# Projections behind the first attention: from plain fp32 products to three products of split operands

**Profiler page.** One profiled execution on the slowest core, in us unless ns is written; L12 is line 12 of the kernel. 1 busy time (PEld: TensorE's weight loads), 2 busy tenths in 40 slices (PEclk: granted clock), 3 DMA queues, 4 the chain that ended last, 5 costly groups with the idle time before them and its releaser, 6 DMA issues.

```text
span 1296.5 us, 20804 instructions
## 1 busy us (share of the span) xinstructions
PE 1192.3 (92%) x7400; PEld 682.4 (53%) x7400; DVE 743.9 (57%) x1173; ACT 501.4 (39%) x699; POOL 344.8 (27%) x201
## 2 busy tenths in 40 slices
PE   5685799999999999999999999999999999999988
PEld 4342245564555645565545645556455655556335
DVE  7666644558445773558535683557734684457812
ACT  1131244325532265224633256323643245322652
POOL 3283780092003800075000910047000830000000
PEclk9887679999999999999999999999999999999999
DMA  8989604382226704275134913267043732257024
GB/s 307 297 317 281 201 2 114 137 214 92 54 64 178 241 24 114 100 180 164 24 94 150 240 52 75 64 193 210 19 114 132 193 118 50 67 167 228 18 116 177
DMA packets 81057, 180.89 MB, mean 140 GB/s; under 512 B 14468, under 2 KB 54356, under 8 KB 71284
## 3 DMA queue, kind: packets, MB, share of 16 engines
q1 hardware_dynamic: 65104, 119.62, 33.2%
q10 hardware_dynamic: 14592, 55.86, 12.7%
q0 software_dynamic: 1280, 4.20, 0.9%
HBM read 106.41 MB, written 21.14 MB: 98 GB/s over the span
## 4 chain that ended last, share of the span: by engine, by line
PE 72%; DVE 8%; DMA 7%; POOL 5%; SPq 3%; issue 3%; ACT 2%; ACTq 0%; DVEq 0%; POOLq 0%
PE psum L1196 9%; PE psum L1147 8%; PE psum L967 8%; PE psum L1007 5%; PE psum L973 4%; PE psum L996 4%; PE psum L1009 4%; PE psum L1008 4%; PE psum L985 4%; PE psum L1101 4%; DVE max L868 4%; PE psum L1112 3%; PE psum L1183 3%; PE psum L1064 3%; SPq L425 3%
## 5 line engine op out<-in xcount | busy, mean ns | idle before, releaser
L868 DVE TENSOR_REDUCE max<-psum 128x1 f32<-128x512 f32 x512 | 326.2, 684 | 121.8 <-PE psum L1147 120.3
L705 ACT ACTIVATE probs<-psum 128x1024 f32<-128x1024 f32 x256 | 248.0, 1022 | 158.5 <-PE psum L1183 157.3
L1147 PE MATMUL psum<-k,q 52*128 52x512 f32 x512 | 198.1, 511 | 32.2 <-DMA k<-low 17.0
L555 POOL TENSOR_TENSOR h<-h_in,tap 128x1024 f32<-128x1024 f32 x7 | 13.3, 1897 | 611.9 <-DVE low L772 611.9
L1147 PEld LDWEIGHTS psum<-k,q 52*128 52x128 f32 x512 | 85.2, 194 | 160.3 <-DVE max L868 102.4
L1196 PE MATMUL psum<-probs,v 128*32 128x512 f32 x1024 | 140.7, 622 | 0.4 <-ACT probs L705 0.3
L1183 PE MATMUL psum<-q,k 54*128 54x512 f32 x512 | 113.8, 444 | 14.3 <-ACT probs L705 7.4
L565 POOL TENSOR_TENSOR h<-h,products 128x1024 f32<-128x1024 f32 x49 | 116.5, 2378 | 3.8
L1007 PE MATMUL psum<-stack 128*128 128x512 f32 x256 | 108.2, 423 | 0.0
L770 DVE CAST high<-low 128x1024 fp32r<-128x1024 f32 x32 | 24.9, 779 | 143.2 <-ACT low L586 115.4
L967 PE MATMUL psum<-h,qkv_w 128*128 128x256 f32 x448 | 103.5, 384 | 0.6 <-POOL h L565 0.6
(11 more groups left out here) (112 smaller groups left out, 1595.7 us busy)
## 6 DMA issues: line engine op xcount, KB each, us to landing
stack<-wd_sorted ACTq DMA_DIRECT2D x40, 1024.0 KB, 6.4
stack<-wd_sorted SPq DMA_DIRECT2D x24, 1024.0 KB, 6.9
stack<-high SPq DMA_DIRECT2D x128, 128.0 KB, 2.4
stack<-low SPq DMA_DIRECT2D x64, 128.0 KB, 2.4
q<-high SPq DMA_DIRECT2D x128, 64.0 KB, 4.0
k<-high SPq DMA_DIRECT2D x128, 64.0 KB, 4.1
h_in<-in_x_lanes SPq DMA_DIRECT2D x9, 512.0 KB, 4.0
x<-in_x_rows SPq DMA_DIRECT2D x8, 512.0 KB, 5.3
```

The source lines that it names most:

```text
L705: nc.scalar.activation(probs[:, u // 2 % 2, u % 2 * 2:u % 2 * 2 + 2, :], psum[:, 2 + u % 2 * 2:4 + u % 2 * 2, :], ACT.Exp)\
L868: nc.vector.reduce_max(max2[:, g, e, i, t:t + 1], psum[:, bank, :], AX_X).then_inc(S["s2_max"], 1)
L1147: nc.tensor.matmul(psum[:, banks[s], :], r(q2[rows, g, i, t * P:(t + 1) * P]), r(k2[rows, g, i, :]), start=True, stop=True).then_inc(S["s2 ...
```

**Old kernel.**

- time, median of 3 runs: 1304.34 us (1303.54 to 1305.98)
- profiled execution: its own time / its span: 1298.3 us / 1296.5 us
- granted TensorE clock, mean: 0.966
- PE busy: 1192.3 us (92%)
- VectorE busy: 743.9 us (57%)
- ScalarE busy: 501.4 us (39%)
- GpSimd busy: 344.8 us (27%)
- chain that ended last: PE 72%, VectorE 8%, DMA 7%, GpSimd 5%, SyncE's queue 3%
- chain, by line: L1101 / L1112: 4% / 3 to 4%
- DMA: 180.89 MB, mean 140 GB/s

**Task.**

```python
# first attention, 16 heads of 32, ALiBi and causal mask
h   = causal_depthwise_conv(x, taps=cond_2048) + b            # 8 taps
q, k, v = split(h @ qkv_w.T + qkv_b)
o1  = softmax(mask(q @ k.T / sqrt(32) + alibi)) @ v
x1  = x + o1 @ out_w.T + out_b
# second attention: x1 is read as 256 channels by 512 positions, 16 heads of 16
Q, K, V = (W @ x1 for W in (Wq, Wk, Wv))                      # each 256 x 512
y   = softmax(mask2(Q.T @ K / sqrt(16) + b0)) @ V
# gated feed-forward, 512 -> 2048 -> 512, weights interpolated from control points
out = x1 + (silu(y @ gate_w.T) * (y @ up_w.T)) @ down_w.T
```

**Patch.** In all batches but batch 0 each of the three projections is computed as three fp32r products, high x high, high x low and low x high, in place of one fp32 product. For this:

- The weights `out_w` and `w2` are split once, in batch 0: ScalarE makes the high parts, which go to DRAM, and VectorE leaves the low parts in place. Each later batch loads the high parts again, 1.0 MB and 0.8 MB, into parts of `q2` and `k2` that are then free; the constant rows that this overwrites are loaded again as well (`refixed`, `refixed2`).
- VectorE splits o1 behind the reciprocal. x1 is split by ScalarE (high) and VectorE (low).
- The query and key products are ordered by half of x1 first.
- Query and key results are split per tile, the high part on ScalarE.
- The mask rows of `k2` are issued ahead of x1's store for groups 0 and 1 and behind group 1's stack for groups 2 and 3.
- VectorE adds x1's halves ahead of the gated product of the feed-forward.

```diff
@@ TensorE
+            def three_terms(out, stat_h, stat_l, moving_h, moving_l, start, stop):
+                nc.tensor.matmul(out, r(stat_h), r(moving_h), start=start, stop=False, skip_group_check=True)
+                nc.tensor.matmul(out, r(stat_h), r(moving_l), start=False, stop=False, skip_group_check=True)
+                return nc.tensor.matmul(out, r(stat_l), r(moving_h), start=False, stop=stop, skip_group_check=True)
...
                 for t, c in PROJECTION:
                     if t == 0:
                         wait("o1_out", c + 1)
-                    last = nc.tensor.matmul(psum[:, t, :], o1[:, c, t * P:(t + 1) * P], out_w[:, c, :],
-                                            start=c == 0, stop=c == CT - 1, skip_group_check=True)
+                    rows = slice(t * P, (t + 1) * P)
+                    if first:
...
+                    else:
+                        last = three_terms(psum[:, t, :], o1_h[:, c, rows], o1_l[:, c, rows],
+                                           out_h[:, c, :], out_w[:, c, :], c == 0, c == CT - 1)
...
+                for t, i in product(range(LT), range(2)) if not first else ((0, 0), (1, 0), (0, 1), (1, 1)):
...
+                            last = three_terms(psum[:, banks[o], :], w2_h[:, i, t, rows], w2[:, i, t, rows],
+                                               x1_h[:, t, :], x1_l[:, t, :], t == 0, t == LT - 1)
...
                 for n in range(CT):
                     if n >= LT:
-                        wait("q2_out", n - LT + 1)
+                        wait("q2_low", n - LT + 1)
...
+                            last = three_terms(psum[:, V2_BANKS[n], 0:L], x1_h[:, t, rows], x1_l[:, t, rows],
+                                               w2_h[:, 2, t, :], w2[:, 2, t, :], t == 0, t == LT - 1)
@@ VectorE
+                    nc.vector.tensor_tensor(inv1[:], psum[:, 6 + g % 2, 0:L], inv1[:], ALU.mult)\
+                        .then_inc(S["o1_made"], 1)
+                    dve.wait_ge(S["o1_made"], fed(b, "o1_made", g + 1))
+                    nc.vector.tensor_copy(r(o1_h[:, g, :]), inv1[:]).then_inc(S["o1_high"], 1)
+                    dve.wait_ge(S["o1_high"], fed(b, "o1_high", g + 1))
+                    nc.vector.tensor_tensor(r(o1_l[:, g, :]), inv1[:], o1_h[:, g, :], ALU.subtract)\
                         .then_inc(S["o1_out"], 1)
...
-                if not first:
-                    gated(b, 0)
-                    rest(b, 0)
+                def x1_rest(t):
+                    dve.wait_ge(S["x1_high"], fed(b, "x1_high", t + 1))
+                    nc.vector.tensor_tensor(r(x1_l[:, t, :]), x1[:, t, :], x1_h[:, t, :], ALU.subtract)\
+                        .then_inc(S["x1_out"], 1)
+
                 wait("res_biased", 1)
                 for t in range(LT):
                     wait("proj_ready", t + 1)
                     nc.vector.tensor_tensor(x1[:, t, :], psum[:, t, :], x1[:, t, :], ALU.add)\
-                        .then_inc(S["x1_out"], 1)
+                        .then_inc(S["x1_out" if first else "x1_made"], 1)
+                    if t == LT - 1 and not first:
+                        gated(b, 0)
+                    if not first:
+                        x1_rest(t)
+                if not first:
+                    rest(b, 0)
 
                 wait("mask_loaded", 48)
-                wait("q2_out", LT)
-                split(b, 0, "high2", "low2")
+                for t in range(LT):
+                    cols = slice(t * D, (t + 1) * D)
+                    wait("q2_high", t + 1)
+                    nc.vector.scalar_tensor_tensor(out=low[:, cols], in0=psum[:, Q2_BANKS[t], :], scalar=SCALE2,
+                                                   in1=high[:, cols], op0=ALU.mult, op1=ALU.subtract)\
+                        .then_inc(S["q2_low"], 1)
                 for t in range(LT):
                     wait("k2_ready", t + 1)
                     nc.vector.tensor_tensor(low[:, (2 + t) * D:(3 + t) * D], psum[:, K2_BANKS[t], :], mask_row[:], ALU.mult)\
                         .then_inc(S["k2_out"], 1)
-                wait("k2_out", LT)
-                split(b, 1, "high2", "low2")
+                for t in range(LT):
+                    cols = slice((2 + t) * D, (3 + t) * D)
+                    wait("k2_high", t + 1)
+                    nc.vector.tensor_tensor(low[:, cols], low[:, cols], high[:, cols], ALU.subtract)\
+                        .then_inc(S["k2_low"], 1)
+                if first:
+                    wait("v2_ready", CT)
+                    for i, rest_flat in enumerate((out_flat, w2_flat)):
+                        dve.wait_ge(weights_high, i + 1)
+                        nc.vector.tensor_tensor(r(rest_flat), plain_flat[i], made_high[i], ALU.subtract)\
+                            .then_inc(weights_low, 1)
@@ ScalarE
+                    for t in range(LT):
+                        act.wait_ge(S["x1_made"], fed(b, "x1_made", t + 1))
+                        nc.scalar.activation(r(x1_h[:, t, :]), x1[:, t, :], ACT.Copy).then_inc(S["x1_high"], 1)
                     inter_rounded(b, 0)
                 for t in range(LT):
                     wait("q2_ready", t + 1)
-                    nc.scalar.activation(low[:, t * D:(t + 1) * D], psum[:, Q2_BANKS[t], :], ACT.Identity, scale=SCALE2)\
-                        .then_inc(S["q2_out"], 1)
+                    nc.scalar.activation(r(high[:, t * D:(t + 1) * D]), psum[:, Q2_BANKS[t], :], ACT.Copy, scale=SCALE2)\
+                        .then_inc(S["q2_high"], 1)
+                for t in range(LT):
+                    cols = slice((2 + t) * D, (3 + t) * D)
+                    wait("k2_out", t + 1)
+                    nc.scalar.activation(r(high[:, cols]), low[:, cols], ACT.Copy).then_inc(S["k2_high"], 1)
@@ SyncE
+                def mask_rows2(g):
+                    for e in range(2):
+                        for i, part in enumerate((aug_h, aug_f)):
+                            row = e * ROWS2 + ONE2 + 2 * i
+                            sp.dma_start(k2[row:row + 2, g:g + 2, :, :].rearrange("p g i n -> p (g i) n"),
+                                         part[:, None, :].broadcast_to([2, 4, D])).then_inc(S["aug_rows2" if g else "aug_rows"], 16)
...
                     for n in range(RING):
                         load_weights(b, n)
+                    wait("aug_low", 1)
+                    mask_rows2(0)
                 wait("x1_out", LT)
                 sp.dma_start(x1_dram[b], x1[:]).then_inc(S["x1_stored"], 16)
                 if not first:
                     wait("proj_ready", LT)
                     sp.dma_start(x_res, x1_dram[b - 1]).then_inc(S["xr_loaded"], 16)
+                    for e in range(2):
+                        row = e * ROWS2
+                        sp.dma_start(q2[row + ONE2:row + MAX2, 0:2, :, :].rearrange("p g i n -> p (g i n)"),
+                                     key_dram[2:6, 0:2 * 2 * D]).then_inc(S["refixed"], 16)
...
-                wait("aug_low", 1)
-                for e in range(2):
-                    for i, part in enumerate((aug_h, aug_f)):
-                        row = e * ROWS2 + ONE2 + 2 * i
-                        sp.dma_start(k2[row:row + 2, :, :, :].rearrange("p g i n -> p (g i) n"),
-                                     part[:, None, :].broadcast_to([2, NG * 2, D])).then_inc(S["aug_rows"], 16)
...
                 for g in range(NG):
+                    if g == 2:
+                        wait("v2_ready", CT)
+                        if not first:
...
+                        mask_rows2(2)
                     stacks2(g)
...
                 if not last:
+                    wait("t2_ready", 2 * 2 * CT)
+                    sp.dma_start(out_high_flat, high_out).then_inc(S["out_high"], 16)
                     stacks1(b + 1)
                     wait("conv_step", 2 * TAPS)
                     sp.dma_start(h_in[:, :, TAPS - 1:], x_lanes[b + 1]).then_inc(S["x_loaded"], 16)
+                    wait("t2_ready", NP)
+                    sp.dma_start(w2_high_flat, high_w2).then_inc(S["w2_high"], 16)
```

More of the change, by code:

```diff
@@ L2 @@
 from contextlib import ExitStack
+from itertools import product
 import concourse.bass as bass
@@ L166, in block_program @@
     key_dram = nc.dram_tensor("key_rows", (6, H1 * L), F32, kind="Internal").ap()
+    high_out = nc.dram_tensor("high_out", (P, CT * D), F32, kind="Internal").ap()
+    high_w2 = nc.dram_tensor("high_w2", (P, 3 * LT * L), F32, kind="Internal").ap()
     alibi_dram = nc.dram_tensor("alibi_rows", (4, H1 * L), F32, kind="Internal").ap()
@@ L178, in block_program @@
         qkv_w = sb("qkv_w", [P, CT, 3 * D])
+        with nc.sbuf_tensor("out_plain", [P, CT, D], F32) as out_plain, \
+                nc.sbuf_tensor("w2_plain", [P, 3, LT, L], F32) as w2_plain:
+            pass
         out_w = sb("out_w", [P, CT, D])
@@ L230, in block_program @@
         warm = sb("warm", [P, 1])
```

(101 more changed lines are left out.)

15 lines of the change are left out of this document (10 added, 5 removed).

**Forecast.** The span was taken as a TensorE chain, its weak spot per batch behind the first attention, where SyncE's twelve copy issues remain the bound. 1304.3 - 13 (seven batches) + 2 (batch 0) = 1293 us, between 1283 and 1302.

**Effect.** Faster: a run takes 1.0% less time than it did.

| | before | after |
|---|---|---|
| time, median of 6 runs | 1304.59 us (1300.14 to 1305.98) | 1290.59 us (1286.15 to 1293.92) |
| ratio | | 0.9898, 95% interval 0.9873 to 0.9922 |
| profiled execution: own time / span | 1298.3 / 1296.5 us | 1293.2 / 1291.4 us |
| granted TensorE clock, mean | 0.966 | 0.958 |
| PE busy | 1192.3 us | 1177.9 us |

What follows compares the result with a forecast made beforehand.

Steps and rivals of the forecast that it cites:

- A fp32 product of 512 columns is 0.86 us, three split passes 0.70: TensorE's projections behind the first attention: sixteen such products save 2.5 us, eight half-wide ones about 0.6, 3.1 us a batch.
- The o1 chain grows, the first half of the projection waits 0.9 us: VectorE before the output projection: a copy and subtraction add about 0.7 us for each of the last two groups.
- TensorE reaches the feed-forward's work behind the projections about 2.3 us earlier: TensorE behind the three projections: it reaches the gated feed about 2.3 us earlier in each batch using split products.
- Query copies start 1.2 us earlier, and their four issues may lose up to another 1 us: SyncE's stack chain: mask rows no longer precede query copies; issues of 4.00 us may shrink if that was mask-row backlog.
- The twelve issues remain the bound: SyncE's stack copies before the second attention: they still bound it, its scores starting 1.3 to 2.3 us earlier, likeliest 1.9.
- 13 us less in seven batches: All batches but batch 0 use the new form; scores likeliest 1.9 us earlier in each, 13 us less together.
- Batch 0 costs 2 us through VectorE's subtractions: Batch 0: two wide subtractions of weights on VectorE, about 4 us of work, of which 2 us were counted.
- 1.8 MB more of loads per batch are free: Later batches' reloads of weight high parts: 1.8 MB more per batch, counted as costing no time.
- The strongest way to the other side was SyncE's queue, at about 1308 us: Six extra copies and reloads delay query copies and next batch's keys over 2 us a batch; slower had chance 0.08.

**Why the prediction was right.**

The main cause: two chains that end together were both shortened by about 2 us. The stage runs from the first attention's shifted scores to the second attention's first scores. In it TensorE's own work and, from the first queries on, SyncE's twelve copy issues with the landing of the last have nearly the same length. On TensorE the query, key and value projections as split products take 8.57 us in place of 10.41. On SyncE the query copies start 0.65 us earlier and their four issues take 1.52 us less (batch 3). The stage of each batch after the first became 2.10 us shorter in the mean, from 37.39 to 35.29 us; seven times this is 14.7 us, and the medians differ by 14.0 us. Shortening one chain gains little or nothing: with plain products and early copies the kernel took 1304.78 us (ratio 0.998, interval 0.9949 to 1.0011), and with split products and only the mask rows of two head groups issued late again it took 1308.60 us (1.0044, 1.0018 to 1.0071).

The forecast was 1293 us, the measured time is 1290.59. The mechanism is the one that was forecast. That the number came out so near is partly luck: the start of the copies, their issues and batch 0 were mis-sized, and the errors partly cancelled. Point by point:

- *A fp32 product of 512 columns is 0.86 us, three split passes 0.70.* Right: the passes start 0.23 us apart, three make 0.69. The Trainium skill, FP8 and Floating Point Precision, section TensorE Precision Notes, says that true fp32 takes four passes through the array. The trace bears this out in time: 0.86 us for a product that the profile records as two matmuls, 3.7 times the 0.23 us of an fp32r pass.
- *The o1 chain grows, the first half of the projection waits 0.9 us.* The wait was 0.68 us in batch 3, but the term was undersized. By its own price the output projection should save eight times 0.16 us, 1.3 us; from its first product to the first query product it saved 0.12 us (6.85 in place of 6.97), so 1.2 us were lost. The splitting adds 0.9 us to each of four groups that now stand back to back on VectorE, so the output projection has next to no part in the gain: the query products start 20.63 us into the stage, 20.79 before. With the output projection plain again and the rest kept, the stage is 34.97 us, 0.3 us better; the time was 1285.63 us, whose interval overlaps that of the change.
- *TensorE reaches the feed-forward's work behind the projections about 2.3 us earlier.* It was 2.00 us in batch 3, 1.84 of them in queries, keys and values.
- *Query copies start 1.2 us earlier, and their four issues may lose up to another 1 us.* They started 0.65 us earlier, measured from the start of the stage, and the four issues took 2.48 us in place of 4.00: one term at half its size, the other at one and a half times, together the 2.2 us that had been added up at most. The slow form was seen in batches 1 to 7 of both records whose mask-row issues cover all four head groups (3.97 to 4.39 us), and in batches 1 to 7 of none whose issues cover two groups (2.45 to 2.50 us), even where these stood right before the query copies as in the old order. This points to the size of the mask transfers, and not to their place alone. It was not tried by itself, and batch 0 speaks against it as the only cause: there the four issues took 3.25 and 2.83 us behind rows for four groups, 2.83 to 3.07 behind rows for two.
- *The twelve issues remain the bound.* Right, but only just. In nearly every batch of the kernel after the scores start 2.54 us behind the last key copy's issue, as they did before. TensorE finishes its own work only 0.05 us before the scores, later than the copy lands, so the profile shows no wait for the copy. When the copies start 2.2 us later, with the mask rows put back before them, the scores start 2.2 us later.
- *13 us less in seven batches.* 14.7 us of stage, so a little more than forecast, 2.10 us a batch where 1.9 was likeliest. In the profiled execution of the kernel after 7.0 us of this are given back before batch 1, which would leave less than 8; the medians differ by 14.0. The profiled execution of the kernel before was 6 us faster than its kernel's median, and its second attention (first scores to the next batch) ran at the full granted clock in batches 1 to 6, so single executions do not settle this difference.
- *Batch 0 costs 2 us through VectorE's subtractions.* The term was undersized, and its reason is not borne out. Batch 1's first score product came 215.5 and 216.7 us after the beginning in two records with the old batch 0, and 219.1 to 223.5 us in the six with the new one: 2.4 to 8.0 us later. In the one of these six that splits no weight, the kernel with plain products and early copies, it came at 221.9 us, so the subtractions are not needed for the cost. In all six TensorE also waits longer in batch 0 for the second attention's maximum rows, 6.9 to 10.1 us in place of 2.4 and 3.8, behind copy issues of SyncE that took 11.1 to 13.5 us in place of 7.6 and 8.2. Why these are slower stays open.
- *1.8 MB more of loads per batch are free.* Nothing contradicts it: the stretch from the first shifted product of the second attention to the next batch takes 61.3 to 61.5 us in batches 1 to 6 of the kernel before, in four of the six of the kernel after, and in all six with the output projection plain again, where 1 MB of the loads is left out. The other two took 62.5 and 63.7 us, but such stretches (63.7 us) stand also in two kernels without any of these loads, one each, and all of them have a granted clock of 0.94 or less.
- *The strongest way to the other side was SyncE's queue, at about 1308 us.* This is what happens when the mask rows of two head groups are issued late again: 1308.60 us. There x1's store starts 23.12 us into the stage, 21.85 before the change, and the reload of constant rows takes 0.98 us of the queue ahead of the mask rows. The change avoids it by one call's place.

**What to carry to other kernels.**

Where two chains of nearly equal length end a stage, price both and shorten both: here one half of the change alone made no measurable difference, the other alone was a loss of 1%, and together they gained 1%. Constant transfers belong in front of the stage, in a time in which the issuing queue has nothing to do. Splitting an operand into parts paid here only where the splitting did not lengthen the chain that feeds TensorE; the output projection, fed by a VectorE chain that was already full, gained nothing.

**What the runs showed of the hardware.**

- The issue of a stack copy in SyncE's queue took 0.59 us, the next one started 0.63 us later, where nothing slowed it, in every kernel. Twelve copies of 64 KB need 7.5 us to be issued and 2.31 us for the last to land. In the first attention's stacks copies of 128 KB took 0.60 to 0.62 us to issue and 2.4 us to land (kernel before), so the number of the copies, and not their bytes, sets such a chain.
- A short wait of TensorE can cost twice. In the two kernels that wait about 1.9 us for the key copy in batches 1 to 6, the granted clock was 0.79 in the first 8 us behind the wait in seven of twelve batches, and the windows (the eight steps from the first scores on, 35.5 us in most batches) took 36.96 to 37.12 us; in the other five it was 1.00. Batch 7 waits 1.4 us in both and had 1.00. In batches 1 to 7 of the six other kernels, 42 in all with waits of 1.1 us or less, it was 1.00 every time. The lower clock followed the wait of 1.9 us in seven of twelve cases and a shorter one in none; what decides between the twelve was not found.
- A longer window (as above, 35.5 us in most batches) is not always the clock. Six windows of 36.06 to 37.12 us had a granted clock of 1.00 throughout; in each of them TensorE waited 0.4 to 1.4 us for a load of the feed-forward's weights (`stack<-wd_sorted`).
